# Integers of a quantized FFN written as int8 and widened by GpSimd's loads, row values spread by broadcast columns, and projection slabs in another order

## The chip, the cores and the metric

One Trainium2 chip; the kernel runs as one program on 8 cores. Four batches are shared out so that cores 2b and 2b+1 each hold half of batch b. The metric is the device time of the slowest core in microseconds (us); lower is better. No core exchanges data with another.

## The reference

The input `x` is 4 x 4096 x 2048 in fp32. It is normalised by rows, and the result `xn` feeds causal attention and a fake-quantized linear layer with ReLU:

```python
xn = _layernorm(x, axis=-1)
K, Q, V = xn @ Wk.T, xn @ Wq.T, xn @ Wv.T
attn = round(softmax(causal(Q @ K.T / sqrt(2048))) @ V * 1e4) / 1e4
xq = fake_quant(xn, 8 bits, per row);  kq = fake_quant(kernel, 8 bits, per column)
y = relu(xq @ kq + fake_quant(bias));  ffn = fake_quant(y, 8 bits, per row)
out = x + attn + ffn        # fake_quant: round(v / scale) * scale, scale = max|v| / 127
```

## The kernel before

Each core owns 2048 query rows ("own") and also needs the 2048 rows of its partner ("other") as keys. It is written by hand, engine by engine, with semaphores. Every matmul unit is 16 matmuls of 128x128 by 128x512, accumulated into one PSUM bank. On TensorE the stages come one after the other:

1. **M units** (64, lines 305 and 323): M = Wq' Wk, so that scores are xc M xc'. Weights arrive by GpSimd's casting DMAs from fp32 to bf16. Beside them VectorE and ScalarE compute the statistics of the 16 own row tiles (`nat` items): `squares(t)` runs on ScalarE behind the M unit that `SQ_AT[t]` names, `row_norm(t)` two units later.
2. **Q' units** (64, line 344): four groups n of 512 rows by 16 column blocks k; u = 16n + k. Beside them two other jobs run. The first makes the transposed own rows: 16 items `xt` (1 MB each) come into the ring `RG` (4 buffers); GpSimd subtracts the row means in place (`xt_centre`, L1006), ScalarE casts the result to bf16 (`xc_cast`, L535), VectorE multiplies by the inverse scales (L769) and rounds by adding and subtracting 1.5 * 2^23 (L775). The second is the FFN kernel in 16 slabs z of 128 columns, in two buffers `FR`: load (`fk_load`, L1103), column maximum on VectorE (`fk_max`, L732), a transpose on TensorE (`fk_transpose`, L272, behind unit 4z+1), the scale (`fk_scale`, L737 to L746), a matmul that spreads it over the partitions (`fk_spread`, L276, behind unit 4z+3), the product (`fk_mult`, L754 and L755) and two ScalarE passes that round it (`nk_round`, L542 and L551), which ScalarE issues for slab z behind its eviction of unit 4z+5 and behind an `xc_cast`. `fk_load(z+2)` waits for `nk_round(z)`. VectorE's order per slab is xt_rows(z+4), fk_scale(z), fk_max(z+1), fk_mult(z).
3. **F units** (64, line 367), the FFN product, i for 16 row tiles by k for 4 blocks of 512 columns. Slabs 0 to 10 of the integer kernel go through HBM (`nk_d`, bf16) to `NK`; slabs 11 to 15 are written to `NK` directly. The first unit needs both halves of `NXB0`, the second of which (`NXB0b`) is loaded when `nk_round(14)` has freed `FR0`. Beside them: the statistics of the other rows (`row_sums`, `row_norm` on ScalarE, `row_scales` on VectorE; four of these tiles run already beside the last group of Q', n = 3), GpSimd's centring of the other rows (L1060), and for each FFN tile bias, maximum, ReLU on ScalarE (L596) and rounding to int8 on VectorE (`y_round`, L882).
4. **Scores and P x** (lines 415 and 434) in four groups, then **output units** (line 463) with the output tile's last steps: eviction (L670), rounding (L674, 2048 columns), addition (L982), store.

Row values (means, inverse scales, column scales) are spread along the free dimension by a matmul of a matrix of ones with a diagonal matrix that VectorE writes (`mu_a_diagonals`, `other_mu_diagonals`, L746). The first spread stands behind M unit 58, waits for the last statistics, and ScalarE then copies the means to `MUB` for GpSimd.

SyncE issues the loads in one order; slab loads and `xt` loads alternate on it.

Of the kernel before, what the change touches and what calls it, by code (L numbers as in the profile page):

```python
# [17 lines left out]
S, E = 4096, 2048  # L18
# [104 lines left out]
def build_nc():  # L123
# [15 lines left out]
    fker = din("fker", [16, 128, 16, 128])  # L139
# [9 lines left out]
    nxT_d = dint("nxT_d", [4, 128, 16, 512], BF16)  # L149
    nk_d = dint("nk_d", [16, 128, 16, 128], BF16)  # L150
# [14 lines left out]
    with es:  # L165
# [15 lines left out]
        T8 = at("T8", 32, [4, 512])  # L181
        NXS = [at(f"NXS{i}", o, [4, 512], BF16) for i, o in enumerate((40, 192))]
        NKS = at("NKS", 44, [16, 128], BF16)
# [3 lines left out]
        DM = at("DM", 200, [2, 512])  # L187
        MUB = at("MUB", 196, [512])
# [35 lines left out]
        ones = small("ones", 128)  # L224
        MSK = small("MSK", 256)
        CM, DG = MSK[:, 0:128], MSK[:, 128:256]
        ST = small("ST", 128).rearrange("p (t k) -> p t k", k=4)
        SX, ISX, SQ, SY, LS, SKC = [small(n, 16) for n in ("SX", "ISX", "SQ", "SY", "LS", "SKC")]
# [17 lines left out]
        s_cm, s_ct, s_dg, s_kb = sem("fk_colmax"), sem("fk_colmax_T"), sem("fk_diag"), sem("fk_scale_row")  # L246
        s_kq, s_kr, s_nk, s_nkst = sem("fk_scaled"), sem("fk_magic"), sem("nk_done"), sem("nk_stored")
        s_dm, s_bc, s_mub, s_xm, s_xc, s_nt, s_nx = sem("mu_a_diagonals"), sem("mu_a_spread"), sem("mu_row_copied"), sem("xt_centred"), sem("xc_done"), sem("xt_scaled"), sem("nx_done")
# [3 lines left out]
        s_nkl, s_nxl = sems("nk_loaded", 16), sems("nxb_loaded", 4)  # L252
        s_f, s_u, s_ry, s_yr, s_ny, s_nyst = sem("ffn_units"), sem("u_evicted"), sem("ry_done"), sem("relu_done"), sem("ny_done"), sems("ny_stored", 2)
        s_mo, s_mob, s_muo, s_xo, s_xos = sem("other_mu_diagonals"), sem("other_mu_spread"), sem("muo_copied"), sem("xco_done"), sems("xco_stored", 2)
# [9 lines left out]
        with nc.Block() as block:  # L264

            @block.tensor
            def _(p):
# [6 lines left out]
                def fk_spread(z):  # L274
                    p.wait_ge(s_dg, z + 1)
                    p.matmul(bank(7)[:, 128:256], ones, DG, start=True, stop=True).then_inc(s_kb, 1)  # L276

                def spread_mu_a(n):
                    p.wait_ge(s_dm, n + 1)
                    if n > 0:  # L280
                        p.wait_ge(s_nx, 4 * n)
                    for j in range(2):
                        for t in range(4):
                            i = p.matmul(bank(5 + j)[:, 128 * t:128 * t + 128], ones, DM[:, j, 128 * t:128 * t + 128],
                                         start=True, stop=True)
                    i.then_inc(s_bc, 1)

                def spread_other_mu(n):
                    p.wait_ge(s_mo, n + 1)
# [4 lines left out]
                    for t in range(4):  # L294
                        i = p.matmul(bank(7)[:, 128 * t:128 * t + 128], ones, DM[:, 0, 128 * t:128 * t + 128],
                                     start=True, stop=True)
# [13 lines left out]
                p.wait_ge(s_cst, 4)  # L310
                for P in range(1, 8):
# [3 lines left out]
                    for t in range(4):  # L315
                        for n in range(2):
# [9 lines left out]
                            if u == 58:  # L326
                                p.wait_ge(s_mm, 16)
                                spread_mu_a(0)
                spread_mu_a(1)

                for n in range(4):
                    for k in range(16):
# [17 lines left out]
                        if n < 2 and k == 15:  # L350
                            spread_mu_a(n + 2)

                for x, (i, k) in enumerate(F_UNITS):
# [3 lines left out]
                    if i == 0:  # L357
                        for z in range(4 * k, min(4 * k + 4, 11)):
                            p.wait_ge(s_nkl[z], 16)
                        if k >= 2:  # L360
                            p.wait_ge(s_nk, 4 * k + 4)
# [107 lines left out]
            def _(a):  # L469
# [17 lines left out]
                def row_sums(tt):  # L487
# [4 lines left out]
                    if tt == 16:  # L492
                        a.wait_ge(s_nxst[1], 128)
                        a.wait_ge(s_xm, 16)
# [43 lines left out]
                def nk_round(z):  # L538
                    x = FR[z % 2]
                    dst = NKS if z < 11 else NK[:, z, :, :]  # L540
                    a.wait_ge(s_kq, z + 1)
                    a.activation(x, x, AF.Identity, bias=CMAG).then_inc(s_kr, 1)  # L542
                    if z == 0:
                        a.wait_ge(s_m, 64)
                    elif z <= 11:
                        a.wait_ge(s_nkst, 16 * z)
                    else:
                        a.wait_ge(s_q, 48)
                        a.wait_ge(s_xcs[0], 64)
                    a.wait_ge(s_kr, z + 1)  # L550
                    a.activation(dst.rearrange("p c e -> p (c e)"), x, AF.Identity, bias=CNMAG).then_inc(s_nk, 1)  # L551
                    if z < 11:
                        a.wait_ge(s_nk, z + 1)
                        a.dma_start(out=nk_d[z], in_=NKS).then_inc(s_nkst, 16)

                a.wait_ge(s_cst, 4)
                for u in range(64):
# [7 lines left out]
                    if u == 59:  # L565
                        a.wait_ge(s_xst[1], 128)
                        a.wait_ge(s_bc, 1)
                        a.activation(MUB, bank(5), AF.Copy).then_inc(s_mub, 1)  # L568
                    if u >= 60:
                        xc_cast(u - 60)  # L570
                for n in range(4):
                    for k in range(16):
                        u = 16 * n + k
                        if k == 0 and n < 3:
# [715 lines left out]
```

## Time and profile before

| | us |
|---|---|
| median of 3 runs (lowest, highest) | 1637.37 (1636.31, 1644.29) |
| the profiled execution | 1633.33 |
| its span, slowest core (core 4) | 1631.8 |
| spans of the cores | 1611.1 to 1631.8 |
| TensorE busy | 1427.0 (87%) |
| VectorE busy | 737.6 (45%) |
| ScalarE busy | 547.4 (34%) |
| GpSimd busy | 210.5 (13%) |

The profile lists, for each line of the kernel, the instructions with their mean duration, how long the engine stood idle ahead of them and who ended the wait. Other views give the busy time by stage, the chain of work that ended last, and the instructions in order of time. TensorE is the busiest engine; the stretches in which it is not busy are what a change beside it can win.

### The profile page before, as it was taken

How to read it: one execution, taken by the hardware profiler on the slowest of the kernel's cores; microseconds unless marked ns; L12 is line 12 of the kernel's file. 1: busy time of each engine (PE TensorE's matmuls, PEld its weight loads, DVE VectorE, ACT ScalarE, POOL GpSimd, SP SyncE). 2: the span in 40 equal slices, each digit the busy share in tenths (PEclk: the TensorE clock that was granted, in tenths of full speed). 3: DMA queues.
4: the chain of work that ended last, by engine and by line, in shares of the span. 5: the costliest groups of instructions: out<-in, count | busy, mean ns of one | idle time of the engine just before them, and what ended most of it. 6: DMA issues, size and time to landing. Idle time of an engine off the chain costs nothing.

```text
span 1631.8 us, 18732 instructions; the slowest of 8 cores (1611.1 to 1631.8 us)
## 1 busy us (share of the span) xinstructions
PE 1427.0 (87%) x6830; PEld 677.1 (41%) x6945; DVE 737.6 (45%) x914; ACT 547.4 (34%) x619; POOL 210.5 (13%) x134
## 2 busy tenths in 40 slices
PE   5899994877777754979999798999999999999997
PEld 2344442333333322434444353455445544444443
DVE  0043866768685332478879442432342111043332
ACT  0243862343434435266631121041014110143333
POOL 3000005405051100325442000000000000000000
PEclk9999997989999887989999899999999999999999
DMA  9994786646565936387984948468446999538641
GB/s 148 178 217 130 211 232 215 199 183 230 200 208 202 275 103 217 108 271 228 325 294 134 307 131 264 152 235 275 166 165 212 321 323 342 191 115 322 229 159 78
DMA packets 95178, 346.46 MB, mean 212 GB/s; under 512 B 7632, under 2 KB 48880, under 8 KB 70128
## 3 DMA queue, kind: packets, MB, share of 16 engines
q1 hardware_dynamic: 33264, 249.77, 46.0%
q0 software_dynamic: 13088, 51.94, 13.0%
q10 hardware_dynamic: 48736, 43.54, 7.9%
q8 instruction: 57, 0.93, 0.2%
q14 instruction: 33, 0.27, 0.1%
HBM read 276.56 MB, written 85.48 MB: 222 GB/s over the span
## 4 chain that ended last, share of the span: by engine, by line
PE 54%; DMA 12%; DVE 10%; ACT 8%; another core or an unknown queue 7%; issue 6%; POOL 1%; ACTq 0%; SPq 0%; DVEq 0%; POOLq 0%
PE pspool L415 14%; PE pspool L463 13%; PE pspool L434 13%; DMA FR<-fker 6%; PE pspool L323 6%; PE pspool L367 5%; DVE U L869 2%; PE pspool L344 2%; DMA KR<-xcT_d 2%; DVE FR L755 2%; ACT FR L542 2%; DVE TMP L871 1%; ACT XN L500 1%; DMA ny_d<-NYS 1%
## 5 line engine op out<-in xcount | busy, mean ns | idle before, releaser
L344 PE MATMUL pspool<-XC,M 128*128 128x512 bf16 x1002 | 245.9, 405 | 1.5 <-issue 0.4
L463 PE MATMUL pspool<-WV,PXB 128*128 128x512 bf16 x1003 | 220.1, 379 | 2.0 <-ACT PXS L659 0.9
L415 PE MATMUL pspool<-KR,QBe 128*128 128x512 bf16 (+1 forms) x909 | 193.7, 373 | 11.0 <-DMA KR<-xcT_d 5.7
L323 PE MATMUL pspool<-WK,WQ 128*128 128x512 bf16 x878 | 192.8, 379 | 6.8 <-DMA WQ<-wq 3.7
L344 PEld LDWEIGHTS pspool<-XC,M 128*128 128x128 bf16 x1024 | 105.9, 104 | 130.7 <-issue 29.3
L463 PEld LDWEIGHTS pspool<-WV,PXB 128*128 128x128 bf16 x1024 | 100.1, 98 | 121.9 <-issue 1.3
L434 PE MATMUL pspool<-PTb,XR 128*128 128x512 bf16 (+3 forms) x752 | 146.2, 352 | 0.7
L415 PEld LDWEIGHTS pspool<-KR,QBe 128*128 128x128 bf16 x928 | 92.0, 99 | 112.3 <-issue 14.8
L323 PEld LDWEIGHTS pspool<-WK,WQ 128*128 128x128 bf16 x896 | 87.5, 98 | 111.8 <-issue 6.7
L639 ACT ACTIVATE PB<-SRall,TMP,SQ 128x1024 bf16<-128x1024 f32 (+3 forms) x40 | 44.3, 1109 | 205.5 <-DVE TMP L913 192.9
L1006 POOL TENSOR_TENSOR RG<-RG,MUB 128x2048 f32<-128x2048 f32 x16 | 73.0, 4567 | 298.7 <-ACT MUB L568 233.4
L732 DVE TENSOR_REDUCE MSK<-FR 128x128 f32<-128x2048 f32 x16 | 58.2, 3638 | 117.1 <-DMA FR<-fker 117.1
L659 ACT ACTIVATE PXS<-pspool 128x512 bf16<-128x512 f32 x64 | 38.1, 595 | 211.3 <-PE pspool L434 181.6
L982 DVE SCALAR_TENSOR_TENSOR RES<-V,RES 128x2048 f32<-128x2048 f32 x16 | 36.7, 2293 | 154.4 <-ACT V L674 154.1
L434 PEld LDWEIGHTS pspool<-PTb,XR 128*128 128x128 bf16 x768 | 72.0, 98 | 70.7
L926 DVE TENSOR_TENSOR SRall<-pspool,RB 128x512 f32<-128x512 f32 x56 | 38.7, 691 | 136.8 <-PE pspool L415 134.8
L434 PE MATMUL pspool<-PTa,XR 128*128 128x512 bf16 (+3 forms) x500 | 92.6, 338 | 5.9 <-ACT PXS L659 5.5
L509 ACT ACTIVATE XN<-RG,ST 128x2048 bf16<-128x2048 f32 x32 | 66.8, 2088 | 91.1 <-DVE ST L726 86.7
L670 ACT ACTIVATE V<-pspool,cst,LS 128x512 f32<-128x512 f32 x64 | 49.5, 777 | 141.3 <-PE pspool L463 125.4
L1060 POOL TENSOR_TENSOR XCo<-RG,MUO 128x2048 bf16<-128x2048 f32 x16 | 72.5, 4534 | 136.4 <-ACT MUO L612 127.7
L580 ACT ACTIVATE QO<-pspool 128x512 bf16<-128x512 f32 x64 | 37.4, 594 | 139.8 <-PE pspool L344 135.3
L367 PE MATMUL pspool<-NK,NXB0a 128*128 128x512 bf16 x256 | 62.2, 387 | 21.7 <-DMA NXB0b<-nxT_d 21.0
(127 smaller groups left out, 1559.4 us busy)
## 6 DMA issues: line engine op xcount, KB each, us to landing
KR<-xcT_d SPq DMA_DIRECT2D x20, 2048.0 KB, 10.4
RG<-xo SPq DMA_DIRECT2D x16, 1024.0 KB, 7.1
xn_d<-XN ACTq DMA_DIRECT2D x32, 512.0 KB, 8.5
RG<-xoT SPq DMA_DIRECT2D x16, 1024.0 KB, 8.4
FR<-fker SPq DMA_DIRECT2D x16, 1024.0 KB, 8.5
RG<-xe SPq DMA_DIRECT2D x16, 1024.0 KB, 9.1
RG<-xeT SPq DMA_DIRECT2D x16, 1024.0 KB, 12.7
WS<-wv SPq DMA_DIRECT2D x16, 1024.0 KB, 15.7
```

Source lines behind the costliest of these rows:

```text
L323: i = p.matmul(bank(b), WQ[a][:, c, 128 * t:128 * t + 128], WK[:, h, c, 512 * n:512 * n + 512], start=(c == 0), stop=(c == 15))
L344: i = p.matmul(bank(b), Mt[k // 8][:, k % 8, c, :], XC[n % 2][:, c, :], start=(c == 0), stop=(c == 15))
L367: j = p.matmul(bank((x + 6) % 7), NXB[n % 2][c // 8][:, c % 8, 128 * t:128 * t + 128], NK[:, 4 * k:4 * k + 4, c, :], start=(c == 0), stop= ...
L415: i = p.matmul(o, QB[g][:, c, 128 * t:128 * t + 128], mv, start=(c == 0), stop=(c == 15))
L434: i = p.matmul(bank(b)[:, 128 * t:512], XR[n % 3][:, k, 128 * (u % 2):128 * (u % 2) + 128], PT[g % 2][:, k, 128 * t:512], start=(m == 0), ...
L463: j = p.matmul(bank(x % 8), PXB[g % 2][:, c, 128 * t:128 * t + 128], WV[:, k, c, :], start=(c == 0), stop=(c == 15))
L509: a.activation(XN[k], RG[it % 4], AF.Identity, scale=ST[:, tt, 0:1], bias=ST[:, tt, 3:4]).then_inc(s_xn, 1)
L639: a.activation(PB[x % 4][:, 0:w], SRall[:, o:o + w], AF.Exp, bias=TMP[:, 28 + t:29 + t], scale=SQ[:, i:i + 1], accum_out=LP[:, i, j:j + 1] ...
L670: a.activation(V[i % 4][:, 512 * k:512 * k + 512], bank(x % 8), AF.Identity, scale=LS[:, i:i + 1], bias=CMAG).then_inc(s_v, 1)
L732: v.tensor_reduce(CM, FR[z % 2].rearrange("p (c f) -> p f c", f=128), axis=AX.X, op=ALU.max, apply_absolute_value=True).then_inc(s_cm, 1)
L1006: g.tensor_tensor(t, t, MUB.rearrange("p (o e) -> p o e", o=1).to_broadcast([128, 4, 512]), op=ALU.subtract).then_inc(s_xm, 1)
L1060: g.tensor_tensor(XCo[m % 2], RG[it % 4].rearrange("p (c e) -> p c e", c=4), MUO[n % 2].rearrange("p (o e) -> p o e", o=1).to_broadcast([1 ...
```

## The change

- **Rounding.** The scaled integers of x (`NXS`), of the FFN kernel (`NKS`) and of the FFN output (`NYS`) are written as int8 by the instruction that computes them, which rounds on writing. VectorE's L775 and L882 and one of ScalarE's two passes in `nk_round` are gone. HBM copies of x and of 8 slabs are int8; GpSimd's DMAs cast int8 to bf16 when they fill `NXB` and `NK`. The other 8 slabs go from `NKS` to `NK` by a casting DMA. All loads of `NXB` are on GpSimd's queue.
- **Layout of the FFN kernel's slabs.** (p, column, c) in place of (p, c, column): the maximum and the product read contiguously; ScalarE's single pass in `nk_round` now reads with a step of 16 fp32 words (64 bytes) per element and writes contiguously.
- **Spreading.** The matmul takes the column itself, broadcast, with the identity; the diagonals are gone.
- **Centring of the own rows.** On VectorE out of PSUM, in place of GpSimd; no `MUB`.
- **Order.** Statistics of the own rows 5 M units earlier and the first spread behind unit 54; `xc_cast` behind M units 57, 59, 61, 63; ring loads of items 4 on wait for the first half of Wk's second part only; `fk_mult(z)` ahead of `fk_max(z+1)`; slabs in the order `SLABS`; two `NKS` buffers.
- **End.** The last output tile is rounded, added and stored in four quarters.

```diff
-SQ_AT = [18, 20, 22, 24] + [34 + 2 * t for t in range(12)]
+SQ_AT = [18, 20, 22, 24] + [29 + 2 * t for t in range(12)]
+SLABS = [8, 9, 10, 11, 0, 1, 2, 3, 4, 5, 6, 7, 12, 13, 14, 15]
-    fker = din("fker", [16, 128, 16, 128])
+    fker = din("fker", [16, 128, 128, 16])
-    nxT_d = dint("nxT_d", [4, 128, 16, 512], BF16)
-    nk_d = dint("nk_d", [16, 128, 16, 128], BF16)
+    nxT_d = dint("nxT_d", [4, 128, 16, 512], I8)
+    nk_d = dint("nk_d", [8, 128, 16, 128], I8)
 # tensor
-                    p.matmul(bank(7)[:, 128:256], ones, DG, start=True, stop=True).then_inc(s_kb, 1)
+                    p.matmul(bank(7)[:, 128:256], TMP[:, 16:17].to_broadcast([128, 128]), identf, start=True, stop=True).then_inc(s_kb, 1)
-                            if u == 58:
+                            if u == 54:
                                 p.wait_ge(s_mm, 16)
                                 spread_mu_a(0)
-                spread_mu_a(1)
...
-                        if n < 2 and k == 15:
-                            spread_mu_a(n + 2)
+                        if n < 3 and k == 0:
+                            spread_mu_a(n + 1)
 # scalar, nk_round(z)
-                    a.activation(x, x, AF.Identity, bias=CMAG).then_inc(s_kr, 1)
...
-                    a.activation(dst.rearrange("p c e -> p (c e)"), x, AF.Identity, bias=CNMAG).then_inc(s_nk, 1)
...
+                    if z >= 2:
+                        a.wait_ge(s_nkst[z % 2], 16 * (z // 2))
+                    a.activation(NKS[z % 2], x.rearrange("p (f c) -> p c f", c=16), AF.Copy).then_inc(s_nk, 1)
-                    if u >= 60:
-                        xc_cast(u - 60)
+                    if u >= 57 and u % 2 == 1:
+                        xc_cast((u - 57) // 2)
-                    a.activation(U[i % 2], U[i % 2], AF.Relu, scale=TMP[:, 24 + i % 2:25 + i % 2]).then_inc(s_yr, 1)
+                    if i >= 2:
+                        a.wait_ge(s_nyst[i % 2], 16 * (i // 2))
+                    a.activation(NYS[i % 2], U[i % 2], AF.Relu, scale=TMP[:, 24 + i % 2:25 + i % 2]).then_inc(s_ny, 1)
 # vector, xt_rows(z)
+                    mu = bank(5).rearrange("p (o e) -> p o e", o=1).to_broadcast([128, 4, 512])
+                    v.tensor_tensor(x, x, mu, op=ALU.subtract).then_inc(s_xm, 1)
...
-                    v.tensor_scalar(NXS[z % 2], T8, MAGIC, MAGIC, op0=ALU.add, op1=ALU.subtract).then_inc(s_nx, 1)
+                    v.wait_ge(s_xm, z + 1)
+                    v.tensor_tensor(NXS[z % 2], x, al, op=ALU.mult).then_inc(s_nx, 1)
...
                     fk_scale(z)
+                    fk_mult(z)
                     if z < 15:
                         fk_max(z + 1)
-                    fk_mult(z)
 # gpsimd
+                for x in range(4):
+                    xt_store(x)
+                for z in range(16):
+                    if z < 12:
+                        xt_store(z + 4)
+                    if z == 5:
+                        nxb_load(0, 0)
+                    nk_out(z)
+                    if z == 12:
+                        for y in range(3):
+                            nk_load(y)
+                    if z == 13:
+                        for y in range(3, 7):
+                            nk_load(y)
+                    if z == 14:
+                        nk_load(7)
+                        nxb_load(0, 1)
...
+                    if m in (5, 9):
+                        for h in range(2):
+                            nxb_load(m // 4 + 1, h)
 # sync
-                for j in range(2):
-                    sp.wait_ge(s_w1[j], 64)
+                sp.wait_ge(s_w1[0], 64)
```

`nk_out(z)` stores `NKS` to `nk_d` for slabs 0 to 7 and to `NK` for slabs 8 to 15; `nk_load(y)` brings slab y back when Q' unit 48 + y is done. Both are DMAs of GpSimd.

## Rows read from the trace of the kernel before

**Rows 1.** Busy time by stage, core 4: stretch, length, busy (instructions), PEclk, DMA share, GB/s.

```profile
0.00:45.00 45.00, 23.80 (x97) 9.95 (x99) 0.19 (x4) 0.00 (x0) 14.68 (x31) 1.00 0.96 151
...
289.98:536.06 246.08, 190.66 (x821) 87.39 (x836) 172.00 (x136) 99.72 (x92) 67.45 (x36) 0.92 0.59 206
536.06:641.80 105.74, 57.71 (x232) 25.56 (x238) 33.84 (x52) 53.28 (x52) 4.75 (x9) 0.79 0.59 182
641.80:884.70 242.90, 229.68 (x1057) 105.66 (x1058) 175.19 (x200) 107.16 (x98) 97.25 (x48) 0.96 0.73 240
...
960.00:1401.00 441.00, 426.52 (x2332) 216.56 (x2376) 123.24 (x205) 78.76 (x132) 0.00 (x0) 0.99 0.73 244
```

**Rows 2.** TensorE in order of time: start, length, line, [idle before, releaser].

```profile
237.50 17.21 PE L323 MATMUL pspool<-WK,WQ 128*128 128x512 bf16 x78
278.73 3.76 PE L284 MATMUL pspool<-DM,ones 128*128 128x128 f32 x16 [24.02 <-DVE DM L782]
...
289.98 0.27 PE L272 MATMUL pspool<-identf,MSK 128*128 128x128 f32 x1
...
536.06 0.30 PE L272 MATMUL pspool<-identf,MSK 128*128 128x128 f32 x1 [3.98 <-DVE FR L755]
...
641.79 3.57 PE L367 MATMUL pspool<-NK,NXB0a 128*128 128x512 bf16 x8 [21.04 <-DMA NXB0b<-nxT_d]
```

**Rows 3.** Waits: total us, times, longest; the first from 282 to 642.

```profile
DVE MSK L732 <- DMA FR<-fker: 117.1, 14, 17.2
...
PE pspool L272 <- DVE FR L755: 60.5, 12, 9.8
...
PE pspool L323 <- ACT M L520: 2.1, 1, 2.1
```

**Rows 4.** Chain of work through one slab of n = 1: start, length, what.

```profile
378.86 9.52 DMA FR<-fker
...
388.92 3.17 issue
392.10 0.95 DVE SKB L754
393.04 2.15 DVE FR L755
...
395.36 1.90 ACT XC L535
397.26 1.90 ACT FR L542
...
399.24 2.01 ACT NKS L551
```

**Rows 5.** VectorE instructions by line: count, duration ns min/median/max.

```profile
L732 DVE TENSOR_REDUCE MSK<-FR x16: 3579/3636/3703, 278.4 to 605.0; 128x128 f32<-128x2048 f32 x16
...
L697 DVE TENSOR_REDUCE TMP<-RG x16: 2274/2276/2287, 85.3 to 224.3; 128x1 f32<-128x2048 f32 x16
...
L769 DVE TENSOR_TENSOR T<-RG,pspool x16: 2270/2276/2289, 254.1 to 515.9; 128x2048 f32<-128x2048 f32 x16
```

**Rows 6.** Slab loads from issue to landing, min/median/max, 282 to 536; then all.

```profile
DMA to landing us min/median/max: 6.4/8.5/9.5
...
DMA to landing us min/median/max: 6.0/8.5/12.8
```

**Rows 7.** ScalarE in order of time in n = 3.

```profile
560.29 2.09 ACT L509 ACTIVATE XN<-RG,ST 128x2048 bf16<-128x2048 f32 x1 [14.64 <-DVE ST L726]
...
568.73 1.99 ACT L542 ACTIVATE FR<-FR,cst 128x2048 f32<-128x2048 f32 x1
```

**Rows 8.** The chain ahead of the first F unit.

```profile
625.19 15.80 DMA NXB0b<-nxT_d
```

**Rows 9.** VectorE and ScalarE in order of time behind F and at the end.

```profile
894.65 1.23 DVE L882 TENSOR_SCALAR NYS<-U 128x2048 int8<-128x2048 f32 x1 [1.74 <-DMA ny_d<-NYS]
...
1623.08 2.00 ACT L674 ACTIVATE V<-V,cst 128x2048 f32<-128x2048 f32 x1
1625.26 2.29 DVE L982 SCALAR_TENSOR_TENSOR RES<-V,RES 128x2048 f32<-128x2048 f32 x1 [9.26 <-ACT V L674]
```

More of the change, by code:

```diff
@@ L180, in build_nc @@
         XC = [at("XC0", 48, [16, 512], BF16), at("XC1", 128, [16, 512], BF16)]
-        T8 = at("T8", 32, [4, 512])
-        NXS = [at(f"NXS{i}", o, [4, 512], BF16) for i, o in enumerate((40, 192))]
-        NKS = at("NKS", 44, [16, 128], BF16)
+        NXS = [at(f"NXS{i}", 192 + 2 * i, [4, 512], I8) for i in range(2)]
+        NKS = [at(f"NKS{i}", 200 + 2 * i, [16, 128], I8) for i in range(2)]
         QO = at("QO", 144, [8, 512], BF16)
@@ L357, in _ @@
                     if i == 0:
-                        for z in range(4 * k, min(4 * k + 4, 11)):
+                        for z in range(4 * k, min(4 * k + 4, 8)):
                             p.wait_ge(s_nkl[z], 16)
                         if k >= 2:
-                            p.wait_ge(s_nk, 4 * k + 4)
+                            for j in range(2):
+                                p.wait_ge(s_nkst[j], 32 if k == 2 else 128)
                         p.wait_ge(s_qe, 64)
@@ L492, in row_sums @@
                     if tt == 16:
-                        a.wait_ge(s_nxst[1], 128)
-                        a.wait_ge(s_xm, 16)
+                        for j in range(2):
+                            a.wait_ge(s_nxst[j], 128)
                     x = RG[it % 4]
@@ L671, in _ @@
                                  scale=LS[:, i:i + 1], bias=CMAG).then_inc(s_v, 1)
-                    if k == 3:
+                    if i == 15:
+                        vs = V[3][:, 512 * k:512 * k + 512]
+                        a.wait_ge(s_v, x + 1)
+                        a.activation(vs, vs, AF.Identity, bias=CNMAG).then_inc(s_vm, 1)
+                    elif k == 3:
                         a.wait_ge(s_v, x + 1)
@@ L1039, in _, with nk_out @@
-                for x in range(17):
-                    if x < 16:
-                        xt_centre(x)
-                    if x > 0:
-                        xt_store(x - 1)
-                nxb_load(0, 0)
-                for z in (8, 9, 10, 0, 1, 2, 3, 4, 5, 6, 7):
-                    nk_load(z)
-                nxb_load(0, 1)
+                    g.dma_start(out=NXB[n % 2][h], in_=nxT_d[n][:, 8 * h:8 * h + 8, :]).then_inc(s_nxl[n], 16)
+                def nk_out(z):
+                    y = SLABS[z]
+                    g.wait_ge(s_nk, z + 1)
+                    if y < 8:
+                        g.dma_start(out=nk_d[y], in_=NKS[z % 2]).then_inc(s_nkst[z % 2], 16)
+                    else:
+                        if z == 0:
+                            g.wait_ge(s_m, 64)
+                        if z == 12:
+                            g.wait_ge(s_q, 48)
+                            g.wait_ge(s_xcs[0], 64)
+                        g.dma_start(out=NK[:, y, :, :], in_=NKS[z % 2]).then_inc(s_nkst[z % 2], 16)
@@ L1089, in item_load @@
                     sp.dma_start(out=RG[n % 4], in_=src).then_inc(s_ld[n % 4], 16)
-                def nxb_load(n):
-                    for j in range(2):
-                        sp.wait_ge(s_nxst[j], 128)
-                    sp.wait_ge(s_f, 16 * (n - 1))
-                    for h in range(2):
-                        sp.dma_start(out=NXB[n % 2][h], in_=nxT_d[n][:, 8 * h:8 * h + 8, :]).then_inc(s_nxl[n], 16)
                 def fk_load(z):
@@ L1149, in rb_load @@
                         sp.wait_ge(s_rst, 16)
-                        sp.wait_ge(s_mob, 4)
+                        for j in range(2):
+                            sp.wait_ge(s_nkst[j], 128)
                     else:
@@ L1234, in _ @@
                         x4_load(i + 3)
-                    sp.wait_ge(s_out, i + 1)
-                    sp.dma_start(out=out_d[128 * i:128 * i + 128, :], in_=RES[i % 4]).then_inc(s_ost[i % 4], 16)
+                    if i < 15:
+                        sp.wait_ge(s_out, i + 1)
+                        sp.dma_start(out=out_d[128 * i:128 * i + 128, :], in_=RES[i % 4]).then_inc(s_ost[i % 4], 16)
+                    else:
+                        for k in range(4):
+                            sp.wait_ge(s_out, 16 + k)
+                            sp.dma_start(out=out_d[1920:2048, 512 * k:512 * k + 512],
+                                         in_=RES[3][:, 512 * k:512 * k + 512]).then_inc(s_ost[3], 16)
                 for j in range(4):
-                    sp.wait_ge(s_ost[j], 64)
+                    sp.wait_ge(s_ost[j], 112 if j == 3 else 64)
     return nc
```

166 lines of the change are left out of this document (47 added, 119 removed).

## The prediction

> **What bounds the kernel now.** I read the busy time by stage first [rows 1]. TensorE is busy 427 of 441 us from 960 on, so nothing is to be won there. In the stretch of the FFN slabs it is busy 191 of 246 us, behind it 58 of 106, in the F units 230 of 243. The time lies between 254.7 (end of the M units: 237.50 + 17.21 [rows 2]) and 641.8. TensorE in order of time [rows 2] shows three gaps. It stands 24 us before the second mean spread at 278.7. It then passes slab transposes from 289.98 (slab 0) to 536.06 (slab 12), so 246.1 / 12 = 20.5 us a slab, where four Q' units need 4 x 3.44 = 13.8 (five M units took 17.21 [rows 2]). And from slab 12 to the first F unit it takes another 105.7. The waits [rows 3] say who is late: the transpose waits for VectorE's product, and VectorE's maximum waits 117 us for slab loads. The chain [rows 4] closes the loop: load 9.5, maximum (shown as issue, 3.2 and more), 0.95, 2.15, cast 1.9, two rounding passes 1.9 + 2.0, and only then the next load. So a slab costs one load and whatever stands between its landing and the next issue.
>
> **Between M and Q'.** Squares of the own rows end 5 units earlier, the first spread stands behind unit 54, and VectorE needs no GpSimd for centring. Four items at 2 x 2.28 (L769 [rows 5]) are 18.5 us with gaps, begun near 221.5 and done near 241; the four casts end about 255.2. The early ring loads also take away the 2.1 us for which TensorE waited on an M eviction [rows 3]: nine units earlier than 254.7 - 2.1 = 252.6 the spread runs, and nothing is late behind it. Q' then starts at 252.6, and TensorE has no gap of 24. The first slab load still waits for the M units' end (its buffer is the weights'): issue 252.8, landing 8.5 later [rows 6], maximum 2.3, transpose 0 at 264. Slab 1 is limited by VectorE's product of slab 0: 264 + 0.3 + 6.9 (two units) + 0.4 + 3.2 (L754, L755) + 2.3 gives a maximum at 277.4.
>
> **The slab loop.** What goes: one rounding pass (2.0), and the product out of the stretch between maximum and rounding (0.95 + 2.15), because it now stands ahead of the next maximum. The maximum reads contiguously: L697 does as many elements contiguously in 2.28 where L732 takes 3.64 [rows 5]; I take 2.3. What is new: the centring moves to VectorE behind the maximum, and `xc_cast`, which ScalarE issues ahead of `nk_round`, waits for it. So the new loop is maximum(z+1), centring of one item 2.28, cast 1.90, `nk_round(z)` R, load(z+2) 8.5, maximum(z+2) 2.28, with some 0.4 of hand-overs: P = 15.4 + R. TensorE's own 13.8 + 0.7 for the two small matmuls + 0.5 (a quarter of a mean spread of 2) = 15.0 is hidden below it; VectorE's work per slab, 2.3 + 4.6 + 0.9 + 3.2 = 11, too.
>
> R is not in the trace: one pass over 2048 fp32, read with a step of 64 bytes. The lower bound is the contiguous pass, 2.0 [rows 4]. For reading with a step the nearest row is L732 (step 512 bytes) against L697: 3.64 / 2.28 = 1.6, so R = 3.2. The upper bound is 4.8, half as much again over that, since another step may cost more. I take 3.2, as L732 reads the very tile. P = 18.6, with 17.4 and 20.2 as ends. Per slab VectorE's row shows 3636 / 2048 = 1.78 ns an element with a step and 1.11 without. The Trainium skill, Vector Engine (DVE) Microarchitecture Reference, section Measured stream behaviour on trn2, says that a port runs at full rate only on runs of at least two adjacent words, that large hops cost about 1.73 ns an element against 1.05, and that a step of 24 words costs 2.50. The row agrees for the large hop; no row here shows a small one. By 2.50 / 1.05 the pass would take 4.8 if ScalarE is held as VectorE is, an estimate from that page.
>
> From 277.4, 11 slabs at 18.6 bring transpose 12 to 482 (before 536.1). That is 54 of the gain.
>
> **Group n = 3.** Here `row_norm` waits for `row_scales`, which stands behind the maximum, and `row_sums` stands ahead of `nk_round`: from the start of L509 to that of L542 pass 8.4 us [rows 7], with row_scales 0.5 that is 8.9. Counted from transpose 12: `row_sums(16)` runs once the last int8 store is down (about -4 to +1), `nk_round(11)` ends at +4.9, the load at +13, maximum 13 at +15.5. Each further slab costs 8.9 + 3.2 + 7 (a load) + 2.3 = 21.4, so maxima 14 and 15 fall at +37 and +58.5, and `nk_round(14)` ends 12.1 later at +70.6. Two other DMAs of GpSimd's go out ahead of NXB0b (+1.4), which lands 15.8 later [rows 8]: first F unit at +88, against 105.7. The integer casts in flight here have no row; fp32 to bf16 on the same queue wrote 151 GB/s [rows 1], at which the 6.8 MB from slab 12's store to NXB0b take 45 of the 60 us there are; I take no wait from it. F starts at 482 + 88 = 570, before 641.8: **71.8 us**.
>
> **The rest.** F units: the first wait inside them follows ScalarE's and VectorE's turn (sums, scales, bias, maximum, ReLU), in which `y_round` and the diagonals were not, save about 1; with the SyncE queue free of the two NXB loads I take 2, bounds 0 and 8 (243 less 16 x 13.8 and the spreads). NXB 2 and 3 now stand on GpSimd's queue between centrings, some 20 us before they are needed; landing 15.8 each pair fits, a cost of 0 to 5. Behind F, `y_round` (1.23 and 1.74 of wait [rows 9]) leaves the path to the second group's key loads: 2.8. At the end the rounding and the addition are 2.0 and 2.29 on the whole tile [rows 9]; a quarter is 0.6 + 0.6, and the store is smaller: 3.4. Spreading by broadcast columns itself costs what it did on TensorE; VectorE's diagonals (up to 4.9 under GpSimd's centring) were hidden in its wait for loads, so they give nothing here.
>
> **Sum.** 71.8 + 2 + 2.8 + 3.4 = 80. The profiled execution took 1633.3 (span 1631.8 and 1.5 around it), 4 below the median of the runs shown; 1633.3 - 80 = **1553**. A median may lie up to 4 above.
>
> **Rivals.**
> - *The strided pass is free on ScalarE* (R = 2.0): 11 x 1.2 + 4 x 1.2 = 18 less: 1535. For it: nothing in the trace shows ScalarE held by a step. Against: L732.
> - *It costs more* (R = 4.8, the page named above speaks for it, in a mechanism of this kernel: `nk_round` is in the loop with no cover): 15 x 1.6 = 24 more: 1577; if also the maximum stays at 3.64, 14 x 1.36 = 19 on top: 1596.
> - *The loop is not closed by the centring* and loads land at 6.4 [rows 6]: TensorE becomes the bound at 15.0 to 15.3 a slab, F starts near 525, time 1508. Against: the order of VectorE and ScalarE in the code.
> - *Loads stretch.* About the same fp32 bytes pass in fewer us; if a slab load takes 12.8 [rows 6], P = 22.9, transpose 12 at 529, F near 629: 1612. For it: the DMA share is already 0.59. Against: shares of 0.73 stand elsewhere [rows 1].
> - *Slower than before: the widening casts.* All NK slabs and all NXB halves now pass GpSimd's queue as int8 to bf16. From slab 12's store on 6.8 MB must be written before F. With a rate w the first F unit falls at transpose 12 + 28 + 6.8 MB / w. Below some 49 GB/s written, a third of what the casting loads do in the first row of [rows 1], this eats the whole gain; at a quarter, 38 GB/s, F starts at 689 and the time is 1672. Against: the casting loads there keep the DMA engines at 0.96 with twice as many bytes read as written, so elements, not conversions, need be no limit.
> - *The change does less than it says*, the arithmetic going but every wait staying with a load: that is the rival of stretched loads, about 1612 to 1630.
>
> **Chances.** Forecast (R near 3.2, 1540 to 1565) 0.36; free pass (1522 to 1540) 0.28; dearer pass or maximum (1565 to 1596) 0.18; TensorE bound 0.06; stretched loads and less 0.07; slower 0.04; the rest 0.01. The range from 1522 to 1596 holds 0.82. A measurement of this kernel can tell about 0.5% (8 us) from no change. Faster by more than that: 0.95; within: 0.01; slower: 0.04.
>
> **What would show it.** Right, if in the profile after: Q' starts near 253 with no gap of 24; slab transposes come 17 to 20 us apart up to slab 12; the slab loop's chain reads load, maximum, centring, cast, `nk_round`; the pass of `nk_round` takes 2.0 to 4.8, which alone chooses among the first three cases; the first F unit follows transpose 12 by 83 to 94; the stages from 960 on keep their lengths. Wrong, if the transposes wait for another engine than this chain, if NXB or NK loads hold the F units, or if slab loads need over 10 us.

## The result and the profile after

| | before | after |
|---|---|---|
| median (lowest, highest), 4 runs each | 1639.53 (1636.31, 1644.29) | 1551.49 (1547.36, 1554.29) |
| the profiled execution | 1633.33 | 1547.36 |
| its span (core 4 in both) | 1631.8 | 1545.8 |

All in us. The ratio is 0.9459 with a 95% interval of 0.9422 to 0.9496: 88 us less by the medians, 86 by the profiled executions, where 80 were forecast for the latter. A die's cores can run slower at a lower granted clock, and such runs are left out everywhere; in experiments 9 to 12 below cores 4 to 7 were so in every run, and these four are compared by the slowest of cores 0 to 3 (median of the kernel after there 1547.3, of the best kernel below, `f_both`, 1496.2), without a ratio.

Busy time by stage, core 4 of the kernel after, columns as in [rows 1]. The first stretch is slabs 0 to 12, the second n = 3 up to the first F unit, the third the F units, the fourth the scores' stage:

```profile
265.18:470.15 204.97, 179.88 (x821) 85.00 (x837) 124.42 (x96) 88.52 (x71) 19.88 (x30) 0.96 0.72 228
470.15:567.10 96.95, 59.23 (x234) 25.91 (x239) 28.12 (x40) 56.84 (x54) 8.52 (x16) 0.80 0.63 206
567.10:808.00 240.90, 230.08 (x1066) 106.59 (x1065) 134.53 (x176) 106.93 (x98) 100.26 (x52) 0.97 0.74 244
882.00:1320.00 438.00, 424.32 (x2328) 215.80 (x2372) 122.57 (x201) 78.78 (x132) 0.00 (x0) 0.99 0.74 243
```

Against [rows 1], slabs 0 to 12 take 205 us in place of 246 for the same 821 matmul records; the granted clock rises from 0.92 to 0.96 as TensorE's busy share of the stretch rises from 0.77 to 0.88; the DMA share is 0.72 in place of 0.59. The scores' stage is what it was (0.97 of it busy in both).

TensorE in order of time, columns as in [rows 2]:

```profile
223.30 1.95 PE L282 MATMUL pspool<-identf,ST 128*128 128x128 f32 x16
...
256.17 3.82 PE L341 MATMUL pspool<-XC,M 128*128 128x512 bf16 x15
...
265.18 0.30 PE L270 MATMUL pspool<-identf,MSK 128*128 128x128 f32 x1
...
400.56 0.30 PE L270 MATMUL pspool<-identf,MSK 128*128 128x128 f32 x1 [0.22 <-DVE MSK L717]
...
421.17 0.45 PE L270 MATMUL pspool<-identf,MSK 128*128 128x128 f32 x1 [6.28 <-DVE MSK L717]
...
470.15 0.30 PE L270 MATMUL pspool<-identf,MSK 128*128 128x128 f32 x1 [2.35 <-DVE MSK L717]
...
491.40 0.33 PE L270 MATMUL pspool<-identf,MSK 128*128 128x128 f32 x1 [5.23 <-DVE MSK L717]
...
534.48 0.45 PE L270 MATMUL pspool<-identf,MSK 128*128 128x128 f32 x1 [4.37 <-DVE MSK L717]
...
566.67 3.54 PE L365 MATMUL pspool<-NK,NXB0a 128*128 128x512 bf16 x8 [22.38 <-DMA NXB0b<-nxT_d]
```

The spread (L282) runs at 223.3 with no wait where one of 24 us stood. The transposes now wait for the maximum itself; the product is off the chain. The span is 86.0 us shorter, and this view says where: 24.8 up to transpose 0 (289.98 to 265.18), 41.1 over slabs 0 to 12, 9.2 from there to the first F unit (105.7 to 96.5), 2.5 in the F units (242.9 to 240.4, up to 807.1), 2.2 from there to the second group's key loads (29.5 to 27.3, at 834.4), 4.6 behind the last matmul (9.7 to 5.1), and 1.6 spread over what lies between the last two, where the wait for keys is the same (5.7 and 5.8).

The waits of all engines from 250 to 640, as in [rows 3]:

```profile
DVE MSK L717 <- DMA FR<-fker: 75.8, 15, 18.0
...
PE pspool L270 <- DVE MSK L717: 39.0, 12, 6.9
...
ACT XC L533 <- DVE RG L748: 36.0, 12, 8.3
...
PE pspool L365 <- DMA NXB0b<-nxT_d: 22.4, 1, 22.4
...
ACT XN L494 <- DMA nxT_d<-NXS: 8.3, 1, 8.3
```

ScalarE's cast waits 36 us for the centring, as forecast: that wait is part of the loop. The last row was not forecast.

The chain of work through one ordinary slab:

```profile
425.02 3.64 ACT NKS L541
...
428.72 5.89 DMA FR<-fker
...
434.94 2.04 issue
436.98 2.29 DVE RG L748
...
439.44 1.72 issue
441.16 3.65 ACT NKS L541
...
444.87 5.88 DMA FR<-fker
```

The two stretches called issue are the rest of the maximum (L717) and the cast (L533). Load, maximum, centring, cast, pass: 16.15 us, in the order forecast.

The instructions on `FR` (duration ns min/median/max), and the landing times of its loads:

```profile
L717 DVE TENSOR_REDUCE MSK<-FR x16: 2273/2286/2287, 262.7 to 531.9; 128x128 f32<-128x2048 f32 x16
...
L541 ACT ACTIVATE NKS<-FR x16: 3628/3638/3756, 282.2 to 551.2; 128x2048 int8<-128x2048 f32 x16
...
DMA to landing us min/median/max: 5.7/6.3/13.6
```

The maximum got 1.35 us shorter, and ScalarE's one pass now costs nearly what the two contiguous ones did [rows 4], 1.90 + 2.01. So the layout moved the step from VectorE to ScalarE.

### The profile page after: what moved, and what is told of

Its sections match the earlier page's. It is cut to its first block, busy times and chain, and to the rows that moved or that the text cites. A ratio compares the mean times of both kernels' runs of the same rounds, so it can differ in the third digit from the quotient of the medians.

```text
span 1545.8 us, 18507 instructions; the slowest of 8 cores (1529.5 to 1545.8 us)
## 1 busy us (share of the span) xinstructions
PE 1413.3 (91%) x6830; PEld 672.6 (44%) x6945; DVE 630.0 (41%) x820; ACT 538.9 (35%) x602; POOL 147.8 (10%) x135
## 3 DMA queue, kind: packets, MB, share of 16 engines
q0 software_dynamic: 14000, 56.66, 14.4%
## 4 chain that ended last, share of the span: by engine, by line
PE 73%; DMA 13%; ACT 6%; DVE 3%; issue 3%; POOL 0%; ACTq 0%; another core or an unknown queue 0%; DVEq 0%; SPq 0%; POOLq 0%
PE pspool L432 14%; PE pspool L413 14%; PE pspool L461 14%; PE pspool L365 12%; PE pspool L321 11%; PE pspool L341 5%; DMA FR<-fker 5%; DMA WQ<-wq 3%; ACT NKS L541 3%; DMA KR<-xcT_d 2%; DMA xn_d<-XN 1%; DMA NXB0b<-nxT_d 1%; DVE U L819 1%; ACT XN L498 1%; ACT XN L494 1%
## 5 line engine op out<-in xcount | busy, mean ns | idle before, releaser
L341 PE MATMUL pspool<-XC,M 128*128 128x512 bf16 x1002 | 238.0, 395 | 1.5 <-issue 0.4
L341 PEld LDWEIGHTS pspool<-XC,M 128*128 128x128 bf16 x1024 | 103.2, 101 | 124.2 <-issue 19.2
L800 DVE TENSOR_TENSOR U<-pspool,SKB 128x512 f32<-128x512 f32 x64 | 42.7, 689 | 93.9 <-PE pspool L365 93.6
L682 DVE TENSOR_REDUCE TMP<-RG 128x1 f32<-128x2048 f32 x16 | 36.4, 2278 | 88.9 <-DMA RG<-xo 88.9
L717 DVE TENSOR_REDUCE MSK<-FR 128x128 f32<-128x2048 f32 x16 | 36.6, 2285 | 75.8 <-DMA FR<-fker 75.8
```

Source lines behind the costliest of these rows:

```text
L341: i = p.matmul(bank(b), Mt[k // 8][:, k % 8, c, :], XC[n % 2][:, c, :], start=(c == 0), stop=(c == 15))
L800: v.tensor_tensor(U[i % 2][:, 512 * f:512 * f + 512], bank((x + 6) % 7), SKB[:, 512 * f:512 * f + 512], op=ALU.mult).then_inc(s_u, 1)
```

## The experiments

Theory A: the loop of load, maximum, centring, cast and pass sets the slabs, each term one for one. Rivals: something else limits the slabs (TensorE, rate of the loads), the layout brings the gain, the casting transfers hold the first F unit.

The ratios are to the kernel before, in brackets the 95% interval. The kernel after was not run again: each experiment ran beside the kernel before, which took 1634.0 us beside experiments 1 to 4 and 1635.8 beside 5 to 8, where it took 1639.5 beside the kernel after. A difference from the kernel after is given by the medians; taken by the ratios it is 1 to 7 us different, mostly smaller. The stages are a second measure. Means over the eight cores of each profiled execution, in us:

| kernel | transpose 0 at | slabs 0 to 12 | from there to F | first F unit at |
|---|---|---|---|---|
| before | 288.4 | 244.5 | 103.5 | 636.4 |
| after | 264.9 | 202.3 | 95.0 | 562.2 |
| 1 old layout | 263.6 | 198.0 | 85.3 | 546.9 |
| 2 pass contiguous | 263.1 | 190.4 | 85.5 | 539.1 |
| 3 product late | 262.8 | 226.8 | 101.1 | 590.7 |
| 4 pass ahead of cast | 262.8 | 181.7 | 93.8 | 538.4 |
| 5 scales earlier | 262.9 | 201.2 | 70.3 | 534.5 |
| 6 both | 262.9 | 183.1 | 68.1 | 514.1 |
| 7 both, old layout | 264.0 | 186.7 | 63.5 | 514.1 |
| 8 spread late | 271.5 | 199.6 | 95.8 | 566.9 |

Cores of one execution differ by up to 13 us over slabs 0 to 12 (196.3 to 209.1 in the kernel after), so a single core shows the pattern and the means show the size.

**1. The old layout of the slabs.** The host's transpose of the slabs goes; the maximum, the product and the load take the views that match (not shown).

```diff
-    fker = din("fker", [16, 128, 128, 16])
+    fker = din("fker", [16, 128, 16, 128])
...
-                    a.activation(NKS[z % 2], x.rearrange("p (f c) -> p c f", c=16), AF.Copy).then_inc(s_nk, 1)
+                    a.activation(NKS[z % 2], x.rearrange("p (c f) -> p c f", f=128), AF.Copy).then_inc(s_nk, 1)
...
```

> One part undone: the FFN kernel's slabs lie as (p, c, column) again, all else as in the changed kernel. Theory (the slab loop is load, maximum, centring, cast, ScalarE's pass): the maximum goes from 2.29 back to 3.64 and the pass from 3.64 to about 2.0, both in the loop, so 0.3 less a slab, some 4 us faster than the changed kernel, about 1547. Rival (the new layout is where the gain comes from): clearly slower than the changed kernel, by the maximum's 1.35 in 14 slabs, 1570.

1536.9 us, ratio 0.940 (0.933 to 0.947). ScalarE's pass is 1.894, the maximum 3.616. On the slowest core slabs 0 to 12 take 202.3 us (205.0 in the kernel after), the rest to the first F unit 86.9 (96.5). The new layout is no source of the gain: in the loop +1.74 on ScalarE and -1.33 on VectorE nearly cancel, and behind slab 12 it costs some 10 us (95.0 against 85.3 in the mean). Of these, 7 lie behind transpose 15, where `NXB0b` also lands sooner (11.9 us on core 1 for 17.3 on core 4 of the kernel after); why it does was not tried.

**2. The pass contiguous as well.** The elements of a slab's integers stand in the wrong order, so the FFN product is another; the work is as large.

```diff
-                    a.activation(NKS[z % 2], x.rearrange("p (f c) -> p c f", c=16), AF.Copy).then_inc(s_nk, 1)
+                    a.activation(NKS[z % 2].rearrange("p c f -> p (c f)"), x, AF.Copy).then_inc(s_nk, 1)
```

> ScalarE's pass in nk_round reads and writes contiguously; the order of elements inside a slab is left wrong, all else as in the changed kernel. Theory: the pass falls from 3.64 to about 2.0 and 1.6 leaves the loop in 11 slabs and three more times beside the last group: about 22 us less, 1529; transposes 15.5 apart on average. Rival (loads or their traffic set the pace): no change, 1551.

1525.2 us, 0.934 (0.926 to 0.943): 26 less (19 by the ratios). This is the price of the stepped reads: 1.74 in each of 16 slabs is 28. Maximum 2.286, pass 1.894; on core 3 slabs 0 to 12 take 192.4, n = 3 to F 84.1.

**3. The product behind the next maximum,** as in the kernel before.

```diff
                     fk_scale(z)
-                    fk_mult(z)
                     if z < 15:
                         fk_max(z + 1)
+                    fk_mult(z)
```

> One part undone: the product of slab z stands behind the maximum of slab z+1 on VectorE again. Theory: 0.96 + 2.23 come back into the loop ahead of the centring, 3.2 us in 14 slabs: 45 us more, about 1596, transposes 20 apart. Rival (the loads' landing sets the pace, the order on VectorE is hidden): no change, 1551.

1575.4 us, ratio 0.964 (0.958 to 0.970): 24 us more than the kernel after, 29 by the ratios. The chain of work, core 3:

```profile
415.67 2.15 DVE FR L737
417.82 2.20 DVE RG L748
...
420.37 1.72 issue
422.08 3.64 ACT NKS L541
...
425.78 5.78 DMA FR<-fker
```

The product stands in the chain again, and a slab takes 19.4 us in the mean (232.5 over slabs 0 to 12). So this swap alone makes 24 to 29 of the 88; the mean first F unit is 28.5 later. It gave less than 3.1 for each of 15 slabs: ordinary steps grew by 2.5 to 4.2, but the two long ones (21.3 and 20.6, see experiment 9) are 19.9 and 19.2 here, and the three steps of n = 3 grew by 1.7 each.

**4. The pass ahead of the cast.** `nk_round` needs nothing of the centring; the code issues `xc_cast`, which does, ahead of it.

```diff
-                        if k % 4 == 1 and n < 3:
-                            xc_cast(4 * n + 4 + k // 4)
                         if k % 4 == 1 and u > 1:
                             nk_round(u // 4 - 1)
+                        if k % 4 == 1 and n < 3:
+                            xc_cast(4 * n + 4 + k // 4)
```

> ScalarE issues nk_round ahead of xc_cast behind each second unit of four, all else as in the changed kernel. Theory (the loop is closed by the cast that waits for VectorE's centring): the pass no longer waits for it, a slab's round trip spreads over two slabs (27.6 / 2 = 13.8) and TensorE's own 15.0 becomes the bound up to slab 12: 2.1 x 11 = 23 us less, about 1528. Rival (the centring is not in the loop, loads set the pace): no change, or slightly more because the ring's buffers come free 3.6 later.

1528.2 us, 0.936 (0.927 to 0.945): 23 less (17 by the ratios). Slabs 0 to 12 take 187.2 on core 4 (15.6 each). The chain, core 4:

```profile
361.18 6.91 PE pspool L341 x32
368.09 0.22 PE pspool L274 x2
368.31 6.91 PE pspool L341 x32
...
375.33 6.91 PE pspool L341 x32
```

The chain runs through matmuls for whole slabs: for most of them the bound has moved to TensorE. Nine of the twelve transposes wait for nothing; the other three stand 16.8 to 18.3 behind the one before and still wait for a maximum, 2.5 to 4.0. So centring and cast did close the loop.

**5. The scales of the other rows ahead of the next maximum.** In n = 3 ScalarE's `row_norm` waits for them.

```diff
                     fk_mult(z)
-                    if z < 15:
-                        fk_max(z + 1)
                     if z >= 12:
                         row_scales(16 + z - 12)
+                    if z < 15:
+                        fk_max(z + 1)
```

> VectorE computes row_scales(16..19) ahead of the maximum of the next slab instead of behind it, all else as in the changed kernel. Theory (in the last group row_norm on ScalarE waits for row_scales, which waits for a slab load; nk_round waits behind row_norm, and the next load for nk_round): the three steps of about 21.4 between the transposes 12 to 15 fall towards TensorE's 15, the first F unit comes about 20 us sooner, 1531. Rival (the steps are set by the loads and by ScalarE's own work of 13 a slab): under 5 us, 1548.

1522.4 us, 0.930 (0.923 to 0.936): 29 less. TensorE in order of time, core 1:

```profile
469.12 0.30 PE L270 MATMUL pspool<-identf,MSK 128*128 128x128 f32 x1 [2.89 <-DVE MSK L717]
...
524.36 0.30 PE L270 MATMUL pspool<-identf,MSK 128*128 128x128 f32 x1 [3.92 <-DVE MSK L717]
538.73 1.87 PE L365 MATMUL pspool<-NK,NXB0a 128*128 128x512 bf16 x4 [5.26 <-DMA NXB0b<-nxT_d]
```

Transposes 12 to 15 lie 55.2 us apart (64.3 in the kernel after), and transpose 15 to F takes 14.4 in place of 32.2: the pass of slab 14 begins 1.4 us behind transpose 15 (525.72) in place of 8.7 (543.20), and `NXB0b` lands 6.9 us behind its issue in place of 17.3. The expectation did not have this second part; why the transfer is so much shorter was not tried.

**6. Both (4 and 5).**

> nk_round ahead of xc_cast and row_scales ahead of the next maximum, both at once. Theory: the two act in different stretches (up to slab 12, and behind it), so the gains add: 24 + 20 under the changed kernel, about 1508. Rival (what one gives the other takes, through longer landings of denser traffic): 1520.

**1499.1 us** (1498.0 to 1503.3), ratio **0.9158** (0.911 to 0.921). It beats both kernels, 52 us below the kernel after: the two gains add (23 + 29). By stage, core 4:

```profile
262.94:454.09 191.15, 180.07 (x837) 85.30 (x836) 123.29 (x96) 89.22 (x71) 19.82 (x30) 0.96 0.78 243
454.09:520.23 66.14, 53.32 (x238) 24.37 (x237) 24.05 (x36) 47.52 (x47) 6.93 (x13) 0.95 0.74 251
```

TensorE is busy 180 of 191 us, and the granted clock of n = 3 is 0.95 where it was 0.80.

**7. Both, with the old layout.** Edits 1, 4 and 5.

> Both orders and the slabs in the old layout (p, c, column): maximum 3.6, ScalarE's pass 1.9. Theory: up to slab 12 TensorE is the bound in both, so the layout no longer matters there; behind it ScalarE saves 1.7 a slab: 2 to 8 us under the one with both orders, about 1503. Rival (the maximum becomes the bound in VectorE's order): 1 us per slab more, 1520.

1500.9 us, 0.9157 (0.910 to 0.922). No difference from 6 in the total. By the stages two differences cancel: slabs 0 to 12 take 3.6 us more in the mean (186.7 against 183.1), the stretch behind them 4.6 less (63.5 against 68.1). Neither layout is better here; what the layout costs depends on the order around it.

**8. The spread behind unit 58.** The statistics and the spread late, as before; centring stays on VectorE.

```diff
-SQ_AT = [18, 20, 22, 24] + [29 + 2 * t for t in range(12)]
+SQ_AT = [18, 20, 22, 24] + [34 + 2 * t for t in range(12)]
...
-                            if u == 54:
+                            if u == 58:
...
-                    if u >= 57 and u % 2 == 1:
-                        xc_cast((u - 57) // 2)
+                    if u >= 60:
+                        xc_cast(u - 60)
```

> One part undone: the own rows' squares behind M units 34, 36, ... again, the first spread behind unit 58, casts behind units 60 to 63. Theory: with the centring on VectorE (4.7 an item from 238 on, the last one centred near 254.5) the casts still end within 3 us of the M units' end, so Q' starts at most 3 us later: about 1553; the gap of 24 had come from GpSimd's centring, the copy of the means and its wait. Rival (the early order closed the gap): Q' starts some 17 us later (five units), 1569.

1554.6 us, 0.950 (0.943 to 0.957). TensorE, core 2:

```profile
262.20 1.86 PE L341 MATMUL pspool<-XC,M 128*128 128x512 bf16 x4 [5.64 <-ACT XC L533]
...
275.54 0.45 PE L270 MATMUL pspool<-identf,MSK 128*128 128x128 f32 x1 [4.42 <-DVE MSK L717]
```

Here transpose 0 comes 10 us later than in the kernel after, but core 2 is not typical: over the eight cores it falls between 266.3 and 279.5, in the mean 6.6 us later than in the kernel after and 17 earlier than before. So the earlier order makes some 7 of the 23.5 won up to there in the mean, and the other 17 go with what this kernel keeps. What that is, the trace of the kernel before shows. VectorE ahead of its second group of diagonals, in order of time:

```profile
254.10 2.29 DVE L769 TENSOR_TENSOR T<-RG,pspool 128x2048 f32<-128x2048 f32 x1 [16.25 <-POOL RG L1006]
...
268.91 4.21 DVE L775 TENSOR_SCALAR NXS<-T 128x2048 bf16<-128x2048 f32 x1
```

It had waited 16 us: for a store of `xn_d` (8.4), behind which ScalarE copied the means, and for GpSimd's first centring (4.5). Then the four rounding instructions (L775), which int8 makes needless, took 12.7 us together, three of them 3.1 to 4.2 each beside GpSimd's centring, the last, when GpSimd was done (272.0), 1.2. Neither part was put back alone. In the total the intervals overlap, and the mean first F unit is 4.7 us later than in the kernel after.

**9. The 2 MB store of `XC` in quarters.** Every fourth slab step of the kernel after is long on its slowest cores (400.56 to 421.17 above, and 330.94 to 352.24); there the two 1 MB stores of `xcT_d` are in flight.

```diff
-                    if pc == 3:
...
-                            g.dma_start(out=xcT_d[2 * n + j][:, :, 0:256], in_=XC[n % 2][:, :, 256 * j:256 * j + 256]).then_inc(s_xcs[n % 2], 16)
+                    g.wait_ge(s_xc, x + 1)
+                    for j in range(2):
+                        g.dma_start(out=xcT_d[2 * n + j][:, 4 * pc:4 * pc + 4, 0:256],
+                                    in_=XC[n % 2][:, 4 * pc:4 * pc + 4, 256 * j:256 * j + 256]).then_inc(s_xcs[n % 2], 16)
...
```

> The centred own rows are stored to HBM in four quarters, each behind its own cast, instead of 2 MB at once behind each fourth, all else as in the changed kernel. Theory (a slab load that meets the 2 MB store lands in 10 to 11 us instead of 6, which makes each fourth step 20 to 21 instead of 16): the long steps fall to 16 to 17, the others grow by up to 1: 0 to 8 us less, about 1547. Rival (the long steps come from something else at each fourth slab, such as the mean spread's 2 us or its wait): the steps keep their pattern, 1551.

1545.5 us by cores 0 to 3, against 1547.3: no difference. TensorE in order of time, core 1:

```profile
335.35 0.30 PE L270 MATMUL pspool<-identf,MSK 128*128 128x128 f32 x1 [0.56 <-DVE MSK L717]
...
351.85 0.30 PE L270 MATMUL pspool<-identf,MSK 128*128 128x128 f32 x1 [2.16 <-DVE MSK L717]
...
402.57 0.27 PE L270 MATMUL pspool<-identf,MSK 128*128 128x128 f32 x1
...
418.63 0.30 PE L270 MATMUL pspool<-identf,MSK 128*128 128x128 f32 x1 [1.75 <-DVE MSK L717]
```

From transpose 1 on the long steps are gone (16.1 to 17.6 throughout), so the store was their cause. In the mean of cores 0 to 3 slabs 0 to 12 are 6 us shorter (196.2 against 202.3). The gain is lost on both sides of them: transpose 0 comes 1.7 us later, and the stretch behind transpose 12 is 3.4 longer (97.5 against 94.1).

**10. The integers of x as bf16.** No int8 for x; the rounding of x is left out.

```diff
-    nxT_d = dint("nxT_d", [4, 128, 16, 512], I8)
+    nxT_d = dint("nxT_d", [4, 128, 16, 512], BF16)
...
-        NXS = [at(f"NXS{i}", 192 + 2 * i, [4, 512], I8) for i in range(2)]
+        NXS = [at(f"NXS{i}", 192 + 4 * i, [4, 512], BF16) for i in range(2)]
...
```

> The scaled own rows are written, stored and loaded as bf16 (this leaves their rounding out, so the values differ), all else as in the changed kernel. Theory (int8 takes an instruction away, its smaller traffic is worth little here): 0 to 4 us more, 1553. Rival of widening casts that cost time: loads of NXB land sooner without the cast and the first F unit comes earlier, 1540.

1555.7 us by cores 0 to 3, 8 more than 1547.3. The `NXB0b` that the first F unit waits for lands after 13.4, 15.0, 22.1 and 22.3 us on cores 0 to 3, where the kernel after has 12.8 to 15.6; the wait itself is 18.2 to 28.2 us in place of 17.5 to 20.7. So reading int8 and widening it is no dearer than reading bf16, which is twice the bytes. What the widening costs by itself is not separated from the bytes, and the transfers into `NK` were not tried.

**11. The diagonal for the slab scales again.**

```diff
-                    p.matmul(bank(7)[:, 128:256], TMP[:, 16:17].to_broadcast([128, 128]), identf, start=True, stop=True).then_inc(s_kb, 1)
+                    p.matmul(bank(7)[:, 128:256], ones, DG, start=True, stop=True).then_inc(s_kb, 1)
...
-                    v.reciprocal(TMP[:, 16:17], TMP[:, 15:16]).then_inc(s_ki, 1)
+                    v.reciprocal(TMP[:, 16:17], TMP[:, 15:16]).then_inc(s_dv, one())
+                    wait_small()
+                    v.tensor_scalar(DG, identf, TMP[:, 16:17], None, op0=ALU.mult).then_inc(s_ki, 1)
```

> One part undone: the slab scales are spread by a matrix of ones with a diagonal that VectorE writes, all else as in the changed kernel. Theory: VectorE writes the diagonal in 0.3 to 0.4 us now that GpSimd computes nothing beside it, and the time lies in VectorE's wait ahead of the product, off the loop: under 1 us, 1551. Rival (a broadcast column is what speeds the slab): 0.5 or more in 14 slabs, 1560.

1547.5 us by cores 0 to 3: no difference. VectorE's group for the diagonal, core 3, from 260 to 480 (busy us, mean ns | idle before it):

```profile
L731 DVE TENSOR_SCALAR MSK<-identf,TMP 128x128 f32<-128x128 f32 x13 | 3.7, 288 | 1.6 <-DVE TMP L729 0.3
```

Spreading by broadcast columns gives nothing for the slabs. The diagonals of the mean spreads were not put back.

**12. On 6: the other rows' spreads two units later.** In 6 the largest wait of TensorE inside the F units is one for the other rows' scales.

```diff
-                    if k == 1 and i % 4 == 0:
+                    if k == (3 if n else 1) and i % 4 == 0:
                         spread_other_mu(n)
```

> As the kernel with both orders (nk_round ahead of xc_cast, row_scales ahead of the next maximum), and the spreads of the other rows' means behind the fourth block of every fourth FFN tile instead of the second, for the last three. Theory (TensorE stands 10.7 ahead of the second of these spreads, waiting for row_scales(23)): two more units, 6.9 us, cover that wait: 1493 if the kernel with both orders takes 1499. Rival (the centring of the other rows, which starts later, then delays the key loads behind the F units): no gain.

1504.0 us by cores 0 to 3, 8 more than the 1496.2 of experiment 6. Waits of TensorE from 515 to 1500, core 1:

```profile
PE pspool L373 <- ACT MUO L594: 13.9, 1, 13.9
...
PE pspool L293 <- DVE ST L711: 3.4, 1, 3.4
```

The wait aimed at is 3.4 where it is 10.9 on core 1 of experiment 6, but a later transpose (L373) now waits 13.9 for the last copy of the means, which ScalarE issues behind a ReLU; cores 2 and 3 show the same (13.5 and 15.0), core 0 does not. The wait was moved and not removed.

## Why the prediction held, step by step

The time (1553 forecast, 1551.5 measured) is nearer than its steps were.

- **M units and Q' start.** The gap of 24 us goes, as forecast. But "Q' then starts at 252.6" missed: 256.17. The early ring loads share the DMA engines with the weights (from 135 to 220 a share of 0.77 in place of 0.58), `WQ` is waited for 4.4 in place of 3.7 us and `WK` 21.8 in place of 21.1, and the wait for the M eviction shrank to 1.4 and did not go. That the early order is the cause, experiment 8 bears out: with the late one the share is 0.61 on core 4, and Q' starts at 252.8 to 254.7 on cores 0 to 5 where the kernel after has 255.0 to 258.2. Transpose 0 fell at 265.2 for 264 all the same, as the first slab load landed in 6.2 us and not in 8.5.
- **The pass R.** 3.2 was taken, by the ratio of L732 to L697. It is 3.638: the stepped duration itself, not the ratio times ScalarE's contiguous pass. In the chain that is +0.44 a slab. Pass free (2.0) and pass at 4.8 both fell.
- **The slab load.** 8.5 was taken from [rows 6]; it is 6.3, and 10.2 to 10.9 where the `xcT_d` store is in flight (experiment 9). An ordinary slab takes 16.15 us for 18.6 forecast: load -2.6, pass +0.4. Of the 11 steps two are 21.3 and 20.6 and two 17.7, so the mean is 17.3, and transpose 12 falls at 470.2 for 482. This is the term that was sized worst.
- **Group n = 3.** The step of 21.4 us is 21.4 and 21.7. But +88 to the first F unit became +96.5. ScalarE's first `row_sums` waited 8.3 us for the last store of `nxT_d`, taken to be down before (transpose 13 comes 21.25 behind transpose 12, where its maximum was forecast at +15.5: 5.8 more), and the stretch behind transpose 15 was 32.2 for 29.5, most of it `NXB0b` at 17.3 for 15.8. So F starts at 566.7 for 570: the loop took 12 us less than forecast and n = 3 took 9 more, and that these nearly cancel is luck.
- **F units** -2.5 for -2, **behind F** 2.2 for 2.8, **the end** 4.6 for 3.4: the quarters hand over earlier, and the last store lands after 2.3 us in place of 3.9.
- **Diagonals worth nothing:** held for the slab scales (experiment 11). **Layout worth 1.35 a slab on VectorE:** held, but its other side on ScalarE is dearer (1.74); the text priced both and did not say that they about cancel.
- **The rivals.** TensorE bound (1508) was rightly kept off by the order of the code, and one swap of two issues lets it in (experiments 4 and 6). The casts as a new bound fell: `NXB0b`, issued behind all of them, landed in 17.3 for 15.8. The stretched loads fell in the median (6.3).
- **The signs.** Three of the prediction's own signs did not come out. Ordinary slabs stand 16 apart and not 17 to 20; F follows transpose 12 by 96.5 and not by 83 to 94; and three slab loads needed over 10 us (13.6, 10.9 and 10.2), which was named as a sign of being wrong. The chain and its order were as forecast.

The long steps, the closing of the loop by the cast, the product's place, the scales' place in n = 3 and the layout's price were shown by runs. Not shown by a run is the share of four parts: the centring on VectorE and the rounding of x in the 17 us up to transpose 0, the second rounding pass of the slabs (2.0 us of the old chain [rows 4]), the quarters at the end, and the integer copies of the slabs with their new order.

## What to carry to other kernels

When a loop is closed by a wait in an engine's issue order, list for each engine which instruction stands ahead of the loop's own and what it waits for: two such swaps gave 52 us more here (49 by the ratios), and a third, the product's, 24 to 29 of the 88. A layout that makes one engine contiguous makes another stepped; price both, and put the step on the engine that is off the chain. A removed wait is worth only as much as the next one behind it is early: look at the next user of the same engine.

## What the runs showed of the hardware

ScalarE pays for stepped fp32 reads as VectorE does: 2048 elements take 1.894 us contiguous and 3.638 with a step of 64 bytes, 1.78 ns an element, and VectorE's maximum takes 2.286 and 3.616 (step 512 bytes). The Trainium skill, SBUF — State Buffer, section Specifications (TRN2), gives lines of 16 bytes that need at least two hits each for full bandwidth; at 64 bytes no line is hit twice, and the trace agrees in kind. The Trainium skill, Vector Engine (DVE) Microarchitecture Reference, section Measured stream behaviour on trn2, states 2.50 ns for VectorE where both sources or the destination step by 24 words; by that the pass would be longer (5.1 us, an estimate from that page). ScalarE, reading one source at 16 words, stands at 1.78, near the 1.73 that the page states for one source in large hops.

A 1 MB slab load landed in 6.3 us in the denser traffic after and in 8.5 before, and took 10.2 and 10.9 beside a 2 MB store. GpSimd's store of `nxT_d` landed after 5.9 us in the median before (bf16, 512 KB), 10.9 after (int8, 256 KB), and 11.5 in experiment 10 (bf16, 512 KB, otherwise the kernel after): in the same kernel twice the size costs 0.6 us, while the same size takes 5.9 or 11.5. What surrounds a transfer weighs more here than its size; whether that is the traffic or the order on the queue was not separated.
